# A transformer kernel on one core: decay maxima in one product, head and norm roots in one instruction, and no filler products in the routing tail

### What does this kernel compute?

```python
# reference.py, cut to the stages that the change touches; x is (16, 128, 256) after batching
def _mlstm_head(q, k, v, ig, fg):
    log_fg = jax.nn.log_sigmoid(fg)
    cs = jnp.concatenate([jnp.zeros((1, 1), q.dtype), jnp.cumsum(log_fg, axis=0)], axis=0)
    ...
    log_D = log_fg_matrix + ig.T
    max_log_D = jnp.max(log_D, axis=-1, keepdims=True)
    D = jnp.exp(log_D - max_log_D)
    qk = q @ (k.T / jnp.sqrt(jnp.asarray(DH, q.dtype)))
    C = qk * D
    normalizer = jnp.maximum(jnp.abs(C.sum(-1, keepdims=True)), jnp.exp(-max_log_D))
    return C / (normalizer + EPS) @ v
...
h = (hf * jax.lax.rsqrt(jnp.mean(jnp.square(hf), axis=-1, keepdims=True) + 1e-06)).astype(h.dtype)
...
x = x + _L0_xattn_ref(_layernorm(x, axis=-1), ctx_1024, ctx_1024, ...)   # eight heads of 32
x = x + _L0_ffn_ref(_layernorm(x, axis=-1), ...)    # top 2 of 8 experts, each holds 320 tokens
x = x + _L1_xattn_ref(_layernorm(x, axis=-1), ctx_1024, ...)
x = x + _L1_ffn_ref(_layernorm(x, axis=-1), ...)    # three quantised blocks with LoRA
```

### What was edited?

The high and low part of each maximum were two tiles, each spread over 128 rows (8 heads by 16 sequences) and multiplied by a product each. Now the two parts of four heads' maxima lie in one tile, the low part in the 64 rows of the other four heads, and one product adds both. GpSimd's two powers of a turn, eight columns for the heads and one for the layer norm, are one of nine columns. VectorE's list is put in a new order around it. The products `keep_warm(4, 3)` and `keep_warm(3, 3)` of the tail, 27 in all that nobody reads, are gone; `keep_warm(12)` after the tail stays. The diff, without the declaration of `head_sel` and of the semaphores:

```diff
@@ -135,17 +135,17 @@
         rstd = sb("rstd", [P, NB])
         bst2 = sb("bst2", [P, 2, 6])
         bag2 = sb("bag2", [P, 2, 2])
-        veps2 = sb("veps2", [P, 2])
-        rstd2 = sb("rstd2", [P, 2])
+
+        under_root = sb("under_root", [P, 2, NH + 1])
+        roots_of = sb("roots_of", [P, 2, NH + 1])
         gates_sb = place("gates_sb", mixed, [P, 2, GT])
         gates_tok = sb("gates_tok", [P, 2 * NH, NB])
-        gmax_hi = sb("gmax_hi", [P, P], F32R)
-        gmax_lo = sb("gmax_lo", [P, P], F32R)
+
+        gmax_parts = sb("gmax_parts", [P, 2, P], F32R)
         gT = sb("gT", [P, P])
         limT = sb("limT", [P, P])
 
-        neg_hi = place("neg_hi", mixed + 8 * KB, [P, NH, P], F32R)
-        neg_lo = place("neg_lo", mixed + 12 * KB, [P, NH, P], F32R)
+        neg_max = place("neg_max", mixed + 8 * KB, [P, NH, P], F32R)
 
 
         scratch = place("scratch", weights, [P, 8 * GT])
@@ -458,16 +458,14 @@
 
             pool.wait_ge(slots_zeroed, 16)
 
-            def head_rms(b):
-
-                pool.wait_ge(ms_ready, b + 1)
-                pool.tensor_tensor(small[:, 4 + b % 2, :], small[:, 2 + b % 2, :], mhalf[:, 0:NH],
-                                   ALU.pow).then_inc(rms_ready, 1)
-
-            def norm2(b):
-                pool.wait_ge(var2_ready, b + 1)
-                pool.tensor_tensor(rstd2[:, b % 2:b % 2 + 1], veps2[:, b % 2:b % 2 + 1], mhalf[:, 0:1],
-                                   ALU.pow).then_inc(rstd2_ready, 1)
+            def roots(b):
+                lo, hi = (0 if b < NB else NH), (NH + 1 if b > 0 else NH)
+                if b < NB:
+                    pool.wait_ge(ms_ready, b + 1)
+                if b > 0:
+                    pool.wait_ge(var2_ready, b)
+                pool.tensor_tensor(roots_of[:, b % 2, lo:hi], under_root[:, b % 2, lo:hi], mhalf[:, lo:hi],
+                                   ALU.pow).then_inc(roots_ready, 1)
 
             def scatter(b):
 
@@ -480,10 +478,8 @@
                         bounds_check=SLOTS - 1, oob_is_err=False).then_inc(scattered[b % 8], 16)
 
             for i in range(LAST):
-                if 2 <= i < NB + 2:
-                    head_rms(i - 2)
-                if 3 <= i < NB + 3:
-                    norm2(i - 3)
+                if 2 <= i < NB + 3:
+                    roots(i - 2)
                 if 7 <= i < NB + 7:
                     scatter(i - 7)
 
@@ -901,7 +897,8 @@
             vec.tensor_copy(seq_sel[:, :], seq_sel_f[:, :]).then_inc(dve_consts, 1)
             vec.tensor_copy(expert_no[:, :], expert_no_i[:, :]).then_inc(dve_consts, 1)
             dve.wait_ge(dve_consts, 3)
-            link(vec.tensor_scalar(head_sel[:, :], head_sel_p[:, :], -1.0, None, ALU.mult))
+            link(vec.scalar_tensor_tensor(out=head_sel[:, :], in0=head_sel_p[:, 0:HU], scalar=-1.0,
+                                          in1=head_sel_p[:, HU:NH], op0=ALU.mult, op1=ALU.subtract))
             vec.tensor_reduce(gate_sum[:, :], ident[:, :].rearrange("p (k r) -> p r k", r=STRIP)[:, 0:2 * NH, :],
                               AX.X, ALU.add).then_inc(gkctx_ready, 1)
             for g in range(NG):
@@ -965,23 +962,30 @@
             vec.tensor_tensor(key_gate, ig, fsum, ALU.subtract).then_inc(gsum_ready, 1)
             dve.wait_ge(gsum_ready, 1)
             link(vec.tensor_tensor_scan(gmax, ones[:, :], key_gate, LOWEST, ALU.mult, ALU.max))
-            vec.tensor_copy(gmax_hi[:, :], gmax).then_inc(split_ready, 1)
-            vec.tensor_tensor(fm, fsum, gmax, ALU.add).then_inc(gsum_ready, 1)
-            dve.wait_ge(split_ready, 1)
-            vec.tensor_tensor(gmax_lo[:, :], gmax, gmax_hi[:, :].bitcast(F32), ALU.subtract).then_inc(split_ready, 1)
+
+            def split_max(half):
+
+                own, other = slice(half * P // 2, (half + 1) * P // 2), slice((1 - half) * P // 2, (2 - half) * P // 2)
+                step(vec.tensor_copy(gmax_parts[own, half, :], gmax[own, :]))
+                if half == 0:
+                    vec.tensor_tensor(fm, fsum, gmax, ALU.add).then_inc(gsum_ready, 1)
+                settle()
+                vec.tensor_tensor(gmax_parts[other, half, :], gmax[own, :], gmax_parts[own, half, :].bitcast(F32),
+                                  ALU.subtract).then_inc(split_ready, 1)
 
             def negate_max(half):
 
-                hs = slice(half * HU, (half + 1) * HU)
-                for part, src, k in ((neg_hi, gmax_hi, 1), (neg_lo, gmax_lo, 2)):
-                    dve.wait_ge(split_ready, k)
-                    vec.tensor_tensor(part[:, hs, :], src[:, :].bitcast(F32).unsqueeze(1).to_broadcast([P, HU, P]),
-                                      head_sel[:, hs].unsqueeze(2).to_broadcast([P, HU, P]),
-                                      ALU.mult).then_inc(negmax_ready, 1)
-
+                dve.wait_ge(split_ready, half + 1)
+                vec.tensor_tensor(neg_max[:, half * HU:(half + 1) * HU, :],
+                                  gmax_parts[:, half, :].bitcast(F32).unsqueeze(1).to_broadcast([P, HU, P]),
+                                  head_sel[:, :].unsqueeze(2).to_broadcast([P, HU, P]),
+                                  ALU.mult).then_inc(negmax_ready, 1)
+
+            split_max(0)
             negate_max(0)
             dve.wait_ge(glim_turned, 1)
             vec.tensor_copy(gT[:, :], bank[4][:, 0:P]).then_inc(glim_copied, 1)
+            split_max(1)
             negate_max(1)
             def weight_sum(l):
 
@@ -1034,13 +1038,13 @@
 
             def mean_square(b):
                 need("den2", "ss")
-                vec.scalar_tensor_tensor(out=small[:, 2 + b % 2, :], in0=den2, scalar=HEAD_EPS, in1=ss,
+                vec.scalar_tensor_tensor(out=under_root[:, b % 2, 0:NH], in0=den2, scalar=HEAD_EPS, in1=ss,
                                          op0=ALU.mult, op1=ALU.add).then_inc(ms_ready, 1)
 
             def scale_heads(b):
-                dve.wait_ge(rms_ready, b + 1)
+                dve.wait_ge(roots_ready, b + 1)
                 vec.tensor_tensor(yh[:, :, :], heads_out[:, b % 2, :, 0:HD],
-                                  small[:, 4 + b % 2, :].unsqueeze(2).to_broadcast([P, NH, HD]),
+                                  roots_of[:, b % 2, 0:NH].unsqueeze(2).to_broadcast([P, NH, HD]),
                                   ALU.mult).then_inc(yh_ready, 1)
 
             def add_heads(b):
@@ -1058,14 +1062,15 @@
 
             def var2(b):
                 need("bag2")
-                vec.tensor_scalar(veps2[:, b % 2:b % 2 + 1], bag2[:, b % 2, 1:2], LN_EPS, None,
+                vec.tensor_scalar(under_root[:, (b + 1) % 2, NH:NH + 1], bag2[:, b % 2, 1:2], LN_EPS, None,
                                   ALU.add).then_inc(var2_ready, 1)
 
             def norm2(b):
-                dve.wait_ge(rstd2_ready, b + 1)
+                dve.wait_ge(roots_ready, b + 2)
                 if b >= 8:
                     dve.wait_ge(scattered[b % 8], 32 * (b // 8))
-                vec.tensor_scalar(xn2[:, b % 8, :], xres[:, b, :], bag2[:, b % 2, 0:1], rstd2[:, b % 2:b % 2 + 1],
+                vec.tensor_scalar(xn2[:, b % 8, :], xres[:, b, :], bag2[:, b % 2, 0:1],
+                                  roots_of[:, (b + 1) % 2, NH:NH + 1],
                                   ALU.subtract, ALU.mult).then_inc(xn2_ready, 1)
 
 
@@ -1155,36 +1160,42 @@
                     weigh(2 * i - 1)
                 if 4 <= i < NB + 4:
                     norm2(i - 4)
+                if two:
+                    scale_heads(i - 3)
                 if route:
                     add_router_bias(jr)
                 if one:
                     sum_squares(i - 2)
+                if two:
+                    add_heads(i - 3)
                 if route:
                     largest(jr)
                 if one:
                     den_1(i - 2)
                 if two:
-                    scale_heads(i - 3)
+                    stats2(i - 3)
                 if route:
                     largest_at(jr)
                 if one:
                     den_2(i - 2)
                 if i + 1 < NB:
-                    query_blocks(2 * i + 3, (0, 1))
+                    query_blocks(2 * i + 3, (0,))
+                if two:
+                    aggr2(i - 3)
                 if one:
                     den_3(i - 2)
-                if two:
-                    add_heads(i - 3)
                 if route:
                     chosen_no(jr)
+                if i + 1 < NB:
+                    query_blocks(2 * i + 3, (1,))
+                if two:
+                    var2(i - 3)
+                if one:
+                    mean_square(i - 2)
                 if i < NB:
                     weigh(2 * i)
-                if one:
-                    mean_square(i - 2)
                 if route:
                     chosen_mask(jr)
-                if two:
-                    stats2(i - 3)
                 if place:
                     rank_1(jp)
                 if i + 1 < NB:
@@ -1193,14 +1204,10 @@
```

(24 more changed lines are left out.)

### What does the profiler show before the change?

The page is one execution under the profiler, slowest core; times in us unless marked ns, Lnnn a source line. Parts: engine busy times, 40 slices in busy tenths (PEclk is TensorE's granted clock), DMA queues, the critical chain, the costliest instruction groups (busy, mean ns, idle before and its releaser), DMA issues.

```text
span 459.2 us, 8268 instructions
## 1 busy us (share of the span) xinstructions
PE 417.8 (91%) x2505; PEld 336.6 (73%) x2505; DVE 354.4 (77%) x1168; ACT 278.8 (61%) x687; POOL 182.1 (40%) x189
## 2 busy tenths in 40 slices
PE   5969999999999999999999999888888789899994
PEld 1536667777645699999999998366776678879773
DVE  6764899999867386766757774269998799889885
ACT  1558788888313556756756663336776387778670
POOL 5210336777886000000000000588876367466520
PEclk9988999999856999999999999979999999999999
DMA  8996050111000425546365430221100000000014
GB/s 267 330 355 219 8 183 25 48 47 40 28 31 18 150 93 176 186 136 216 131 198 163 142 102 29 86 78 46 36 16 1 1 1 1 0 0 0 2 44 138
DMA packets 34135, 43.32 MB, mean 94 GB/s; under 512 B 4802, under 2 KB 28990, under 8 KB 34096
## 3 DMA queue, kind: packets, MB, share of 16 engines
q1 hardware_dynamic: 28768, 34.94, 23.8%
q0 software_dynamic: 3728, 7.86, 5.1%
q10 hardware_dynamic: 1600, 0.05, 0.2%
HBM read 34.46 MB, written 11.53 MB: 100 GB/s over the span
## 4 chain that ended last, share of the span: by engine, by line
PE 40%; DVE 17%; POOL 13%; issue 12%; SPq 8%; ACT 7%; DMA 2%; DVEq 0%; POOLq 0%; ACTq 0%
POOL gath L499 6%; PE bank L1515 5%; PE bank L1743 5%; PE bank L1744 4%; PE bank L1745 4%; DVE w_lo L1142 3%; SPq L346 3%; PE bank L1762 2%; PE bank L1763 2%; PE bank L1761 2%; POOL small L464 2%; POOL rstd L516 2%; PE bank L1612 2%; SPq L342 2%; PE bank L1903 2%
## 5 line engine op out<-in xcount | busy, mean ns | idle before, releaser
L499 POOL DMA_INDIRECT gath<-experts_dram,dest x32 | 34.0, 1063 | 149.1 <-DMA experts_dram<-y_sb 141.2
L1612 PEld LDWEIGHTS bank<-v_aug,scratch 128*128 128x128 f32 x256 | 32.8, 191 | 17.1 <-DVE scratch L948 8.9
L464 POOL TENSOR_TENSOR small<-small,mhalf 128x8 f32<-128x8 f32 x16 | 26.7, 1666 | 43.9 <-DVE small L1037 43.8
L1743 PE MATMUL bank<-xT_hi,w_hi 128*128 128x320 f32 x128 | 41.0, 320 | 2.1 <-issue 1.1
L726 ACT ACTIVATE h_ring<-bank,b_cur 128x320 f32<-128x320 f32 x64 | 32.9, 528 | 13.1 <-PE bank L1745 11.8
L510 POOL TENSOR_TENSOR hg_lo<-xnT,hg_hi 128x512 fp32r<-128x512 f32 x24 | 31.1, 1301 | 23.5 <-ACT hg_hi L765 23.5
L1761 PE MATMUL bank<-h_hi,w_hi 128*128 128x320 f32 x128 | 40.3, 315 | 0.0
L1763 PE MATMUL bank<-h_lo,w_hi 128*128 128x320 f32 x128 | 39.5, 309 | 0.0
L1745 PE MATMUL bank<-xT_hi,w_lo 128*128 128x320 f32 x128 | 39.5, 309 | 0.0
L1744 PE MATMUL bank<-xT_lo,w_hi 128*128 128x320 f32 x128 | 39.5, 309 | 0.0
L1762 PE MATMUL bank<-h_hi,w_lo 128*128 128x320 f32 x128 | 39.5, 309 | 0.0
(11 more groups left out here) (215 smaller groups left out, 1272.4 us busy)
## 6 DMA issues: line engine op xcount, KB each, us to landing
w_raw<-in_L_ffn_w SPq DMA_DIRECT2D x16, 1024.0 KB, 5.6
slots_dram<-zero_row POOLq DMA_DIRECT2D x1, 2560.0 KB, 14.6
ctxT<-in_ctx_T SPq DMA_DIRECT2D x4, 512.0 KB, 8.9
ctx_tok<-in_ctx SPq DMA_DIRECT2D x4, 512.0 KB, 10.8
xin<-slots_dram SPq DMA_DIRECT2D x8, 256.0 KB, 5.1
experts_dram<-y_sb SPq DMA_DIRECT2D x8, 256.0 KB, 4.7
xres<-in_x SPq DMA_DIRECT2D x3, 512.0 KB, 6.4
wraw<-in_qweights_T SPq DMA_DIRECT2D x6, 256.0 KB
```

Source lines behind the costliest of these rows:

```text
L464: pool.tensor_tensor(small[:, 4 + b % 2, :], small[:, 2 + b % 2, :], mhalf[:, 0:NH], ALU.pow).then_inc(rms_ready, 1)
L499: pool.indirect_dma_start(out=gath[:, b % 4, k, :], out_offset=None, in_=experts_dram[:, :], in_offset=bass.IndirectOffsetOnAxis(ap=dest[: ...
L1612: ins = mm(bank[4 + b % 2][:, hh * HA:(hh + 1) * HA], cmat[:, u % 2, h, :], v_aug[:, b % 2, hh, :], start=True, stop=True)
L1743: mm(dst, w1_hi[:, c, fs], xT_hi[:, c, :], start=(c == 0), stop=False)
```

### How fast was the old version?

| what | value |
|---|---|
| median of 3 timed runs | 463.02 us (461.35 to 466.06) |
| the profiled execution's own time | 461.6 us |
| its span | 459.2 us |
| mean granted TensorE clock | 0.957 |
| PE, DVE, ACT, POOL busy over the span | 91%, 77%, 61%, 40% |
| from 66 to 116 us, granted clock | 1.00 |
| from 126 to 136 us, granted clock | 0.50 |
| from 136 to 146 and 146 to 156 us, granted clock | 0.67 and 0.81 |

### What was predicted before the run?

With TensorE and VectorE both full in the loop, VectorE was to become its limit. The sum 1.5 + 1 + 4 - 1.7 - 0.7 = 4.1 us off 463.0 gave 458.9 us, range 454.8 to 463.6.

### Did it help?

Run time went down by 1.1%.

The changed kernel takes 457.18 us, the median of 4 runs (456.03 to 459.15), beside 464.54 us for the kernel before on the same chip (461.35 to 468.82, 4 runs). The ratio is 0.9887, with a 95% interval of 0.9839 to 0.9936: 1.1% or about 5.2 us faster. Some executions of a kernel fall in a slower state, here the one of 468.82 us: the ratios leave them out and the medians do not, so the medians can lie further apart than the ratio says. The profiled execution took 459.15 us with a span of 457.4 us, against 461.6 and 459.2 us before. So the two profiles lie only 1.8 us apart: the profiled execution of the changed kernel is the slowest of its four, and that of the kernel before is near its fastest.

What follows compares the result with a forecast made beforehand.

Steps and rivals of the forecast that it cites:

- the unread products: Tail: three groups on the chain cost 4.3 us; nearly all was expected to go, a gain of 4 us.
- the loop: Loop of scores: merged product relieves TensorE, VectorE becomes the limit; about 1.5 us won between 56 and 116 us.
- the clock: Tail: at 0.50, twelve weight products cost 6.0 us, not 4.34: 1.7 us lost, plus 0.7 us for attention values.
- the merged root: Tail: the separate root of 0.58 us leaves a chain passing through it about twice more, a gain of 1 us.
- three groups on the chain of waits: Tail: unread products costing 1.28 + 1.72 + 1.28 = 4.3 us, with inputs of the transposes behind them ready by then.
- adverse case: Clock stays at 0.50 into the first expert, costing some 8 us against a gain of 6.5: 464.5 us.
- the lead of the front: Front of the loop: what is saved there is lost, as VectorE waits there for a transfer.

### Why was the prediction right, and which of its steps were not?

The forecast was 458.9 us, 4.1 us less than before, with a range of 454.8 to 463.6. The time is 457.18 us, and by the ratio the gain is 5.2 us. That the sum came out so close is in part luck: it took 4 us for the unread products and 1.5 us for the loop, both too much, and against them 2.4 us for the clock, also too much, while the merged root, with the new order, gave more than its 1 us.

**Main cause.** The changed kernel has a shorter routing tail, and enters the experts at full clock. The stretch from the loop's last value products to the first transposes of expert slots fell from 33.2 to 29.6 us in the profiles, while the loop gave nothing (its end came 1.9 us later in the profiled execution) and the experts took the same, 305.1 against 305.2 us. Two parts of the change do this together. The merged root, with the new order of VectorE's list, shortens GpSimd's chain of roots and scatters: of two kernels that both keep the 27 unread products, the one without it has a tail of 31.3 us and the one with it 29.9. Leaving out the 27 products then keeps the gain. With them put back into the changed kernel the tail was as short (29.9 us), but the granted clock was back at 1.00 from 128 us on, TensorE was through at 145.0 us, sat idle for 4.63 us ahead of the slots, began the experts at 0.50, and took 309.0 us from there to the end. The ratio was 1.0005 in place of 0.9887: with everything of the change but this, nothing was gained. With the twelve products ahead of the experts taken from the changed kernel instead, an idle stretch of 2.11 us did the same: 308.1 us, ratio 0.9982. And where the 27 products were back and thirty stood in place of the twelve, TensorE had no idle stretch there, and the experts took 305.0 us at full clock.

The 3.6 us between the two profiled tails are not all the change's. A kernel with the merged product alone has the list of the tail as before, and its tail took 31.3 us in place of 33.2: its clock was 1.00 from 128 to 132 us, where the kernel before had 0.50. It then waited 3.39 us for the slots and took 307.1 us to the end. The profiled execution of the kernel before had no such wait, since its clock came back only after 136 us; which of the two courses its timed executions take is not shown.

**The unread products on the chain, 4 us expected: the step that failed.** The prediction added up three groups on the chain of waits, 4.3 us, and said that nearly all of it would go, since the transposes behind them had their inputs by then. They had not, and the timeline of the kernel before has the sign of it, a wait of 0.18 us for rows that VectorE makes from GpSimd's root. A fourth group stood on the same chain and was not in the sum:

```profile
129.95 0.69 PE L1515 MATMUL bank<-ident,xn 128*128 128x128 f32 x2 [0.18 <-DVE xn L1068]
```

```profile
141.20 0.66 PE bank L1554 x3
```

With the 27 products alone taken from the kernel before, the tail fell by 1.4 us, TensorE waited 1.47 and 1.91 us for the normalised rows, and at its end it waited for the slots, behind the last scatter (2.15 us to land) and their own transfer (2.72 us). The chain names the last to finish, and the next in line stood right behind: four unread products of 1.87 us hid a wait that was 1.91 us without them. Even the 1.4 us are within what the clock alone did to this tail (31.3 us with all the products in). What the products did cost was not in the sum: the clock of the first expert.

**The clock, a loss of 2.4 us expected, too large and not where it is paid.** The twelve weight products of the later attention grew from 4.34 to 5.41 us on the chain, 1.1 in place of the 1.7 us expected, and its value products from 5.42 to 5.56 us, 0.1 in place of 0.7: in the kernel before, too, the clock was 0.50 between 144 and 148 us. These products are done while the slots are on their way: in the changed kernel a TensorE at half clock is ready as the slots land, and without the twelve products behind them it had to wait 2.11 us. What a half clock costs here is in the first expert, 2 to 4 us (307.1 to 309.4 us against 305.0 to 305.2), and the forecast had that only as its adverse case for the changed kernel. It came the other way round: three kernels with the unread products in the tail and twelve ahead of the experts had the clock back in the tail by 128 us, were idle for 3.39 to 5.04 us, and began the experts at half clock, where the changed kernel did not. The page "TensorE: Matmul & The Clock Gate" of the Trainium skill says in its section "Why this matters for your kernels" that longer idle gaps between bursts of products are to be avoided. The idle stretch of 4.63 us ahead of the expert agrees, as the granted clock behind it was 0.50. The products in the tail show that filling one gap can open another, where a transfer sets the next start.

**The loop, 1.5 us expected.** That VectorE limits the loop held: it is busy for 9.61 to 9.69 of each 10 us from 76 us on. That the lead of the front is lost at a transfer held too, and it was worse than said. The first sum of squares came 3.5 us earlier, the idle time ahead of the first dequantisation grew from 1.08 to 5.05 us, and TensorE started again at half clock for some 9 us, so that the loop of the profiled execution ended 1.9 us later than before. Four profiled kernels with the front of the changed one ended the loop at 119.7, 120.2, 122.7 and 124.6 us, two with the front of the kernel before at 120.8 and 121.5. With the dequantisations one turn later the wait and the half clock were gone and the loop ended at 117.8 and 117.2 us in the two kernels that have it. The timed gain of that step is not sure: the ratio went from 0.9887 to 0.9848, and the intervals overlap. The merged product alone, with the wait left in, gave nothing: ratio 1.0038.

**The merged root, 1 us expected: the mechanism was right.** Of two kernels with the 27 products, the one with the merged root and the new order has a tail of 29.9 us and the one without has 31.3; of two without these products it is 29.6 and 31.8. So the two are worth 1.4 to 2.2 us together in the tail; the new order was not tried apart. Start to start, GpSimd's turn in the tail with its roots and two scatters fell from 4.92 (122.23 to 127.15 us) to 4.49 us (124.03 to 128.52 us). The page "Perfetto Trace Analysis" of the Trainium skill, section "GPSIMD Engine Instruction", advises to take GpSimd's times from start to start, as the reported durations are unreliable. Here the two ways give the same: 0.43 us from start to start, and 0.38 us by the reported durations (1.83 us for the nine columns against 1.67 + 0.54 us).

**What stays open.** The profiled pair gives 1.8 us, the timed runs 5.2. One execution of each kernel was profiled, that of the kernel before (461.6 us) 2 us below the median of 25 of its executions beside the experiments (463.56), and that of the changed kernel 2 us above its own median. How often the others meet the half clock at the front, or at the experts, is not seen. Two profiled kernels that are the same up to there ended the loop at 119.7 and 124.6 us, behind waits of 1.21 and 3.85 us for the scales, which shows that such a spread is there, and not how it is shared out. The lead at the front varies as well: in four profiled kernels with the same list there the first sum of squares began at 40.21, 40.55, 41.38 and 42.93 us. Nor is a filled gap a promise: with the 27 products alone taken from the kernel before, TensorE was idle for only 0.18 us ahead of the slots, and still had a granted clock of 0.57 between 156 and 160 us and 308.0 us to the end.

### What carries over to other kernels?

Ahead of taking filler products out, or putting them in, find what sets the start of the next stage. Here it was a transfer: ending 4.63 or 2.11 us ahead of it cost 3 to 4 us at half clock, and 30 products that ended more than 1 us behind it gained nothing. A term read off a chain of waits says what stood last, and not what its removal gives: look at when the inputs behind it were ready (4.3 us on the chain gave 1.4 us in the tail), and at what the removal does to the clock further on. A lead that an engine gains ahead of a fixed transfer is lost, and can cost clock as well; with the step that waited moved one turn later, the loop ended 3.0 us ahead of the kernel before, where the changed kernel ended it 1.9 us behind.

### What did the runs show of the hardware?

A TensorE that the profile shows as busy all the time can stay at half clock. In the kernel before it was busy for 4.00 of 4 us between 132 and 136 us, at a granted clock of 0.50, with small weight products, router products and filler among them, and in the changed kernel for 8 of 8 us between 140 and 148 us, also at 0.50. In the changed kernel with the 27 products back, whose clock fell at a like place, it was 0.71 from 124 us and 1.00 from 128 us on, with the same list of products in the tail as the kernel before. The page "TensorE: Matmul & The Clock Gate" of the Trainium skill, section "What's actually happening", describes a gate that halves the clock at rest and opens with activity; the two levels are those of the windows here, 0.50 and 1.00, or 1.2 and 2.4 GHz, and windows between them hold a change of level. The stretches above differ from this: TensorE was busy throughout them and the clock stayed at 0.50, and the measurement decides.

With an idle stretch of 2.11 us ahead of the experts the products behind it met half clock: it stood at 1.00 through the transposes themselves (148 to 152 us) and fell afterwards, to 0.57 between 152 and 156 us. The cost shows later than the gap. Every profiled kernel has a further 1.1 us of idle time between these transposes and the expert's products, the changed kernel too, whose clock stayed at 1.00.

GpSimd's power of two operands costs by the column: 0.54 to 0.58 us for one column on 128 partitions (1.02 us at one place, the last root of the kernel before), 1.67 us for eight and 1.83 us for nine. An instruction for the ninth column alone costs more than the ninth column in a longer one, 0.54 against 0.16 us.
